# Layer-norm statistics taken inside the matmul pass, and input tiles reloaded inside the output loop, in a fused attention-projection + FFN kernel

## What was changed

The layer norm is split in two. `ln_prep` (statistics to scale and bias of a tile) is emitted in the last column block of every pass, right after the tile's last bn_stats, and leaves its results in one column per tile (`rstdt`, `nmbt`). `ln_apply` only applies them. At the end of a chunk, each output tile is followed at once by the load of the next chunk's tile into the same part of `xnat` and by its transposes; before, these came after all output tiles. Chunk 0's input is loaded ahead of the loop as before.

```diff
-        rstd = [sbuf("rstd0", [128, 1], F32), sbuf("rstd1", [128, 1], F32)]
-        nmb = [sbuf("nmb0", [128, 1], F32), sbuf("nmb1", [128, 1], F32)]
+        rstdt = sbuf("rstdt", [128, 8], F32)
+        nmbt = sbuf("nmbt", [128, 8], F32)
@@ nci_matmuls, after bn_stats of tile i
                 state["bank_free"][bk] = sV.n - 1
+                if nci == NNC - 1:
+                    ln_prep(i, i % 2)
@@
-        def ln_stats_apply(i, iset, evac_wait, write_out=None, t0=0):
-            lf = state["ln_free"][iset]
+        def ln_prep(i, iset):
+            lf = state["lnset_free"][iset]
+            st_v = sV.n
 
             @block.vector
-            def _(v, i=i, iset=iset, evac_wait=evac_wait, lf=lf):
-                if evac_wait:
-                    v.wait_ge(sV.h, evac_wait)
+            def _(v, i=i, iset=iset, lf=lf, st_v=st_v):
+                v.wait_ge(sV.h, st_v)
                 if lf is not None:
                     v.wait_ge(lf[0].h, lf[1])
                 sV.inc(v.bn_aggr(mv[iset][:, :],
...
-                sC.inc(sc.activation(rstd[iset][:, :], stdt[iset][:, :],
+                sC.inc(sc.activation(rstdt[:, i:i + 1], stdt[iset][:, :],
                                      AF.Exp, scale=-0.5))
...
-                sV.inc(v.tensor_scalar(nmb[iset][:, :], mv[iset][:, 0:1],
-                                       rstd[iset][:, 0:1], -1.0,
+                sV.inc(v.tensor_scalar(nmbt[:, i:i + 1], mv[iset][:, 0:1],
+                                       rstdt[:, i:i + 1], -1.0,
                                        ALU.mult, ALU.mult))
...
+        def ln_apply(i, write_out=None, t0=0, extra=None):
+            pd = state["prep_done"][i]
...
-                    sc.wait_ge(sV.h, ab_v)
+                    sc.wait_ge(sV.h, pd)
...
@@ main loop
+        input_chunk(0, t0s[0], chunk_sizes[0] // 128)
+        state["x1t_ready"] = sV.n
         for c, chunk in enumerate(chunk_sizes):
...
-            input_chunk(c, t0, nt)
-            x1t_in = state["x1t_ready"]
...
             for i in range(nt):
-                ap = ln_stats_apply(i, i % 2, attn_done_v)
-                x2t_i = transpose_tile(i, [(sC, ap[0])])
+                apv = ln_apply(i)
+                x2t_i = transpose_tile(i, [(sC, apv)])
                 router_tile(i, i % 2, x2t_i)
...
-            new_xnat_free = []
             for i in range(nt):
-                ln_stats_apply(i, i % 2, ffn_done_v, write_out=out, t0=t0)
-                new_xnat_free.append((sC, sC.n))
-            state["xnat_free"] = new_xnat_free
+                apv = ln_apply(i, write_out=out, t0=t0)
+                if i < nxt_nt:
+                    in_g = [None]
+
+                    @block.gpsimd
+                    def _(g, i=i, apv=apv, nt0=t0s[c + 1]):
+                        g.wait_ge(sC.h, apv)
+                        in_g[0] = gdma(
+                            g, xnat[:, i * D:(i + 1) * D],
+                            xin[nt0 + i * 128:nt0 + (i + 1) * 128, :])
+                    transpose_tile(i, [in_g[0]])
+            if nxt_nt:
+                state["x1t_ready"] = sV.n
```

More of the change, by code:

```diff
@@ L188, in build_program @@
             "ln_free": [None, None],
+            "lnset_free": [None, None],
+            "prep_done": [0] * 8,
             "rt_free": [None, None],
@@ L642, in _ @@
             @block.scalar
-            def _(sc, iset=iset, ve_v=ve_v):
+            def _(sc, i=i, iset=iset, ve_v=ve_v):
                 sc.wait_ge(sV.h, ve_v)
@@ L652, in _ @@
             @block.vector
-            def _(v, iset=iset, sq_v=sq_v):
+            def _(v, i=i, iset=iset, sq_v=sq_v):
                 v.wait_ge(sC.h, sq_v)
-                sV.inc(v.tensor_scalar(nmb[iset][:, :], mv[iset][:, 0:1],
-                                       rstd[iset][:, 0:1], -1.0,
+                sV.inc(v.tensor_scalar(nmbt[:, i:i + 1], mv[iset][:, 0:1],
+                                       rstdt[:, i:i + 1], -1.0,
                                        ALU.mult, ALU.mult))
-            ab_v = sV.n
-            applies = []
+            state["lnset_free"][iset] = (sV, sV.n)
+            state["prep_done"][i] = sV.n
+        def ln_apply(i, write_out=None, t0=0, extra=None):
+            pd = state["prep_done"][i]
             if write_out is not None:
@@ L670, in _ @@
                     @block.scalar
-                    def _(sc, i=i, iset=iset, ab_v=ab_v, qt=qt, ob=ob,
-                          of=of):
+                    def _(sc, i=i, pd=pd, qt=qt, ob=ob, of=of, extra=extra):
                         if qt == 0:
-                            sc.wait_ge(sV.h, ab_v)
+                            sc.wait_ge(sV.h, pd)
+                            if extra is not None:
+                                sc.wait_ge(extra[0].h, extra[1])
                         if of is not None:
@@ L679, in _ @@
                             xnat[:, i * D + qt * 1024:i * D + (qt + 1) * 1024],
-                            AF.Identity, bias=nmb[iset][:, 0:1],
-                            scale=rstd[iset][:, 0:1]))
+                            AF.Identity, bias=nmbt[:, i:i + 1],
+                            scale=rstdt[:, i:i + 1]))
                         sc.wait_ge(sC.h, sC.n)
@@ L688, in ln_stats_apply, with _ @@
                                 sSs[(gidx2[0] - 1) % NS].n)
-                    applies.append(sC.n)
             else:
                 @block.scalar
-                def _(sc, i=i, iset=iset, ab_v=ab_v):
-                    sc.wait_ge(sV.h, ab_v)
+                def _(sc, i=i, pd=pd, extra=extra):
+                    sc.wait_ge(sV.h, pd)
+                    if extra is not None:
+                        sc.wait_ge(extra[0].h, extra[1])
                     sC.inc(sc.activation(
@@ L696, in _ @@
                         xnat[:, i * D:(i + 1) * D],
[L697 to L701, removed]
+                        AF.Identity, bias=nmbt[:, i:i + 1],
+                        scale=rstdt[:, i:i + 1]))
+            return sC.n
         def router_tile(i, iset, x2t_ok):
@@ L855, in build_program @@
             ffn_done_v = sV.n
-            new_xnat_free = []
+            nxt_nt = (chunk_sizes[c + 1] // 128
+                      if c + 1 < len(chunk_sizes) else 0)
+            assert nxt_nt <= nt
             for i in range(nt):
-                ln_stats_apply(i, i % 2, ffn_done_v, write_out=out, t0=t0)
-                new_xnat_free.append((sC, sC.n))
-            state["xnat_free"] = new_xnat_free
+                apv = ln_apply(i, write_out=out, t0=t0)
[10 more added lines that the diff above has]
+                state["x1t_ready"] = sV.n
         fin = tuple((s, s.n) for s in (sHs + sGs + sSs) if s.n)
```

## The computation

```python
def reference(data, mask, weight, bias, Wb, bf, Wr, A, Bm):      # data 4 x 4096 x 4096
    # block-sparse projection: 32 x 32 blocks of weight are kept where the mask has any bit
    bm = mask.reshape(128, 32, 128, 32).sum(axis=(1, 3)) > 0
    w  = (weight.reshape(128, 32, 128, 32) * bm[:, None, :, None]).reshape(4096, 4096)
    x  = layernorm(data + data @ w.T + bias)                      # eps 1e-5, no gain
    # FFN: dense matmul plus a routed low-rank term (8 experts, rank 16, top 2)
    p  = softmax(x @ Wr.T); tp, ti = top_k(p, 2); tp /= tp.sum()
    g  = scatter(tp at ti)                                        # tokens x 8
    h  = einsum('ti,eri->ter', x, A)
    lora = einsum('ter,te,eor->to', h, g, Bm) * 2.0
    return layernorm(x + x @ Wb.T + bf + lora)
```

## Baseline

| What | us |
|---|---|
| Time, median of 3 runs (lowest, highest) | 3270.01 (3265.79, 3270.19) |
| Profiled execution, its own time | 3268.46 |
| Its span on the slowest core (core 5) | 3266.9 |
| Spans of all cores | 3228.8 to 3266.9 |
| Busy: TensorE, VectorE, ScalarE | 2402.0, 891.4, 405.6 |
| First layer norm of chunk 0, 946 to 1044 us: TensorE busy | 32.18 of 98 |
| Boundary of chunks 0 and 1, 1598 to 1732 us: TensorE busy | 45.14 of 134 |
| Boundary of chunks 1 and 2, 2563 to 2670 us: TensorE busy | 32.15 of 107 |
| Granted TensorE clock in these three; from 1732 to 1800 us | 0.58, 0.64, 0.64; 1.00 |

### Its profile

How to read it: one execution, slowest core, us unless ns; L and a number is a source line. 1 busy time by engine, 2 the same in 40 slices (tenths; PEclk the granted TensorE clock), 3 DMA queues, 4 the chain that set the end, 5 groups by cost and what they waited for, 6 DMA issues and landing times.

```text
span 3266.9 us, 49198 instructions; the slowest of 8 cores (3228.8 to 3266.9 us)
## 1 busy us (share of the span) xinstructions
PE 2402.0 (74%) x21109; PEld 1939.4 (59%) x21109; DVE 891.4 (27%) x1573; ACT 405.6 (12%) x417; POOL 90.7 (3%) x158
## 2 busy tenths in 40 slices
PE   1375665757664888888539999569999369968993
PEld 1254554545553776767428888448888258846883
DVE  1634445353433111111122222322222122232221
ACT  0011010110122212121220000110000210010002
POOL 2000000000000000000000000000000000000000
PEclk6587877878776999999769999779999689978997
DMA  9766575655420655556562323103333645522443
GB/s 102 124 138 125 115 150 100 137 111 124 105 53 1 139 125 126 137 115 148 150 162 81 107 81 107 54 1 104 83 102 85 167 146 147 147 80 77 137 134 130
DMA packets 264256, 364.00 MB, mean 111 GB/s; under 512 B 38626, under 2 KB 173794, under 8 KB 249570
## 3 DMA queue, kind: packets, MB, share of 16 engines
q1 hardware_dynamic: 204602, 207.66, 22.5%
q0 software_dynamic: 50224, 119.63, 22.3%
q10 hardware_dynamic: 9216, 33.56, 2.6%
HBM read 377.69 MB, written 102.76 MB: 147 GB/s over the span
## 4 chain that ended last, share of the span: by engine, by line
PE 68%; ACT 10%; DVE 7%; DMA 7%; issue 6%; ACTq 1%; POOL 0%; DVEq 0%; SPq 0%; POOLq 0%
PE pmm L469 58%; ACT wtb L436 6%; PE pmm L464 3%; DMA out<-outstg 3%; DVE wstg L402 2%; PE pT L592 2%; DVE bs2t L341 2%; ACT xnat L694 2%; ACT outstg L677 2%; DMA xnat<-xin 2%; PE pT L423 2%; DMA mstg<-mask 1%; PE pH L834 1%; PE pmm L478 1%; DMA wstg<-w 1%
## 5 line engine op out<-in xcount | busy, mean ns | idle before, releaser
L469 PE MATMUL pmm<-wtb,x1t 128*128 128x256 bf16 x16384 | 1927.0, 277 | 0.0
L469 PEld LDWEIGHTS pmm<-wtb,x1t 128*128 128x128 bf16 x16384 | 1585.8, 99 | 261.7 <-issue 2.7
L489 DVE SCALAR_TENSOR_TENSOR xnat<-pmm,xnat 128x256 bf16<-128x256 f32 x512 | 217.2, 424 | 1795.4 <-PE pmm L478 920.9
L436 ACT ACTIVATE wtb<-pT 128x1024 bf16<-128x1024 bf16 x256 | 247.6, 1022 | 1206.3 <-PE pT L423 1205.5
L592 PE MATMUL pT<-ident,xnat 128*128 128x128 bf16 x1024 | 106.7, 283 | 284.1 <-DVE x1t L603 105.5
L423 PE MATMUL pT<-ident,wstg 128*128 128x128 bf16 x2048 | 179.8, 246 | 152.3 <-DVE wstg L402 81.2
L592 PEld LDWEIGHTS pT<-ident,xnat 128*128 128x128 bf16 x1024 | 89.9, 129 | 300.5 <-issue 298.1
L423 PEld LDWEIGHTS pT<-ident,wstg 128*128 128x128 bf16 x2048 | 145.9, 111 | 185.6 <-issue 181.6
L493 DVE BATCH_NORM_STATS2 bnbt<-xnat 128x6 f32<-128x256 bf16 x512 | 218.6, 427 | 53.5 <-DVE xnat L489 0.9
L645 ACT ACTIVATE stdt<-vpe 128x1 f32<-128x1 f32 x32 | 6.5, 203 | 1412.3 <-DVE vpe L638 1404.7
L464 PE MATMUL pmm<-wtb,ones 1*128 1x256 bf16 x512 | 143.0, 279 | 51.8 <-ACT wtb L436 49.7
(11 more groups left out here) (54 smaller groups left out, 333.3 us busy)
## 6 DMA issues: line engine op xcount, KB each, us to landing
wts<-wtb SPq DMA_DIRECT2D x32, 2112.0 KB, 16.2
mstg<-mask POOLq DMA_DIRECT2D x32, 1024.0 KB, 10.2
wstg<-w POOLq DMA_DIRECT2D x32, 1024.0 KB, 10.0
wstg<-wb POOLq DMA_DIRECT2D x32, 1024.0 KB, 9.7
out<-outstg ACTq DMA_DIRECT2D x64, 512.0 KB, 3.0
xnat<-xin POOLq DMA_DIRECT2D x16, 1024.0 KB, 10.7
wstg<-am POOLq DMA_DIRECT2D x1, 1024.0 KB, 10.0
wstg<-bm POOLq DMA_DIRECT2D x8, 128.0 KB, 11.1
```

The costliest lines, as they stand in the source:

```text
L436: sC.inc(sc.activation(wtb[slw][:, :].rearrange("p (kt n) -> p kt n", n=NCW) [:, gp * 8:(gp + 1) * 8, sub * 128:sub * 128 + 128], pT[kk][: ...
L469: mm = t.matmul(pmm[bk][:, 0:NCW], x1t[:, kt * maxchunk + i * 128: kt * maxchunk + (i + 1) * 128], wtb[sl][:, kt * NCW:(kt + 1) * NCW], st ...
L489: sV.inc(v.scalar_tensor_tensor(sl_ap, pmm[bk][:, 0:NCW], 1.0, sl_ap, ALU.mult, ALU.add))
```

## A guess before measuring

The prediction took the time lost between passes, where tiles wait on VectorE's order, as what the change could shorten, the passes keeping their pace. Gains of 66 + 13 + 3 + 2 = 84 us gave 3186 us, range 3168 to 3203 us.

## Measured

Change in run time: -2.5%.

| | before | after |
|---|---|---|
| Time, median of 10 runs, us | 3269.32 | 3192.48 |
| Ratio (95% interval) | | 0.9751 (0.974 to 0.9763) |
| Profiled execution, its own time | 3268.46 | 3189.98 |
| Its span, slowest core | 3266.9 (core 5) | 3188.4 (core 7) |

A forecast was written before the change was run, and what follows sets the result against it.

The forecast's parts named there:

- Layer norm between the passes: Between attention and FFN pass: period falls from 15.5 to about 10.4 us, 5.1 us less in 5 + 5 + 3 periods, 66 us.
- the first normalization of each gap: Between attention and FFN pass: gains nothing, as the statistics of all tiles precede it on ScalarE.
- Boundary of chunks 1 and 2: Second chunk boundary: pass can begin some 5 us after tile 3's input lands, near 2636 us and not 2649.3, 13 us.
- Boundary of chunks 0 and 1: First boundary: only statistics between output tiles go, about 1 us each, most perhaps returning as output DMA waits, 3 us.
- The last output: Last output, at the kernel's end: loses the same statistics between output tiles as the first boundary, 2 us.
- The passes: Inside the matmul passes: TensorE has its weights and keeps its pace; nothing moved costs more than a free VectorE slot.
- The rival: Passes: less idle time before them lowers TensorE's granted clock, 4% over some 2100 us, 3270 us; chance of same time 0.03.
- The sum: Whole kernel: 66 + 13 + 3 + 2 = 84 us faster, so 3186 us.

## Afterwards

### Why the prediction was right

The main cause is the order of VectorE's instructions between the attention and the FFN pass. Before, the statistics of a tile stood on VectorE behind the complete router of the tile before, and the normalization on ScalarE waited for them, so transposes, router and normalization of the tiles ran one after another, 15.5 us a tile. With the statistics ahead of the router the normalization of the next tile waits only for the router's exp on ScalarE, and a tile takes 10.4 us. The three gaps between the passes shrank from 119.6, 110.5 and 73.2 us to 93.2, 85.1 and 56.8 us, 68 of the 81 us measured. With only this part of the change made, the kernel took 0.9792 of the time before, and its gaps were the same 93.2, 85.1 and 57.0 us.

The order can be read in the trace of the kernel before (core 5). The data of tile 1's bn_aggr had been ready since the end of the pass at 947.9 us, yet it runs at 964.35, behind `wselt`, the last step of tile 0's router:

```profile
964.21 0.21 DVE L774 COPY wselt<-pWT 8x128 bf16<-8x128 bf16 x1 [0.52 <-PE pWT L767]
964.35 0.56 DVE L635 BATCH_NORM_AGGREGATE mv<-bnbt 128x2 f32<-128x96 f32 x1
...
966.18 3.80 ACT L694 ACTIVATE xnat<-xnat,nmb,rstd 128x4096 bf16<-128x4096 bf16 x1 [0.41 <-DVE nmb L655]
```

Point by point:

- **Layer norm between the passes: 13 periods of 5.1 us, forecast 66 us, measured 68 us.** The period fell from 15.5 to 10.4 us (medians over the cores), as forecast. Making the next normalization wait for the last router step again, with nothing else changed, brought it to 13.9 us and took 44.8 us back. So of the 5.1 us, 3.4 are the normalization running beside the router's small steps, and the other 1.7 are the statistics themselves. The forecast gave the first normalization of each gap no gain. It did gain a little: it starts 2.6 us after the last matmul, where it started 3.0 to 3.4 us after it. Where the statistics stand, as long as it is ahead of the router, does not matter: taken one tile ahead in the layer norm loop and not in the matmul pass, they gave gaps within 0.4 us and a ratio of 0.9763 (0.9743 to 0.9783), beside 0.9751 (0.974 to 0.9763) with all of them in the pass.
- **Boundary of chunks 1 and 2: the pass starts soon after the last input lands, forecast 13 us, measured 11.9 us.** The copies of the transposed input stood on VectorE behind the statistics of all six output tiles, and those behind the outputs on ScalarE. Now the transposes follow each input as it lands. The input itself did not come sooner: tile 3's was issued 61.4 us after the pass's last matmul before and 62.1 us after (medians), but the pass starts 16.4 us after that issue in place of 29.5. With the output side left as it was and only the attention side changed, this boundary stayed at 91.4 us. The two kernels that kept this output side and altered only the layer norm between the passes had 76.9 and 77.0 us here, 13.6 and 13.5 us less than before, so the 1 us missing from the forecast is no more than the scatter between runs.
- **Boundary of chunks 0 and 1: only the statistics between output tiles go, forecast 3 us, measured 1.8 us.** Here the sixth input was already the last thing to come, and it still is. The statistics that left ScalarE's stream came back almost whole as waits for output DMAs: these grew by 6.2 us at this boundary, and from 97.8 to 122.9 us over the span of the slowest core. The last output gained 1.1 us where 2 were forecast, for the same reason (its waits grew by 4.6 us).
- **The passes.** They were to keep their pace, and the FFN passes of chunks 1 and 2, behind their shortened gaps, took 376.4 and 250.9 us in both kernels, at a granted clock of 1.00, the higher of TensorE's two levels (2.4 GHz). The rival, in which shorter idle stretches cost 4% in the passes, did not come. A small loss of clock did, clearly in one place: the attention pass of chunk 2 took 1.4 us more. Before, all 8 cores took 243.9 us for it, at 1.00 from the start. After, three cores still did, and on the other five, with 245.3 to 245.7 us, the granted clock in its first 20 us was 0.90 to 0.93. Before, TensorE transposed nearly all of four tiles just ahead of this pass (112 of 128 transposes between 2636.9 and 2648.2 us, core 5); after, it sat idle for 12.4 us and then transposed one tile in 3.8 us (core 7). In the kernel with this boundary left as it was, again no core lost clock here. That the missing work ahead of the pass is the cause, and not the outputs still being written beside it, was not isolated.
- **The sum.** The gaps and the end together lost 83 us (84 forecast), in part because small misses cancel: two more between the passes, three less at the boundaries and the end. The other stretches grew by 4.6 us together, which leaves the 78.5 us by which the slowest core's span fell. The first of these, 2.1 us up to the end of the first pass, is most likely the run: over the four other kernels of this study, which don't touch its weight preparation either, that stretch lies between 940.6 and 943.0 us.

The diff moves two things, and only one of them acts. Moving the reload into the output loop does nothing once the statistics are out of that loop: outputs are on ScalarE, loads on GpSimd, and transposes and copies on TensorE and VectorE. Written with the reload put back behind the loop, the program gives every engine the same instructions with the same waits in the same order, so that kernel was not run. With the statistics still in the loop the move is harmful: the reload moved alone made the kernel 75 us slower (ratio 1.0229), since the statistics of the next output tile then wait for a load of some 10 us and its transposes, 25.3 us from one load to the next in place of about 15.

The Trainium skill, Perfetto Trace Analysis, section "Tensor Engine Instruction (MATMUL, LD_WEIGHTS)", states that "ACT/DVE/GPSIMD are strict FIFO". The traces agree: before the change a bn_aggr whose data had been ready since the end of the pass ran only after the router of the tile before it, and its tile was normalized 15.5 us after the previous one.

What stays open is how much of the remaining 10.4 us a tile could still go. The exp of the router stands ahead of the next apply on ScalarE, and an order with the apply first was not tried.

### What to carry to other kernels

Where several engines work tile by tile and every engine keeps its program order, look in the timeline for a small instruction whose data are ready early but which stands behind another tile's long chain; moving 2 us of statistics ahead of a router gave 5.1 us a tile, two thirds of it from the overlap that they had blocked. Moving two stages together can hide that one of them does nothing, or even harms alone, so compare the order on each engine before crediting a part. An engine relieved of work ahead of a stream that waits for DMAs gains little: at the first boundary 6.2 us came back as longer waits, and 1.8 us were gained.

### What the runs showed of the hardware that was not expected

Writing a tile's output (four quarters of 512 KB) takes about 8.2 us at the end of the kernel after, where nothing is loaded: consecutive applies of the chain there are 4.11 us apart with a second quarter between each two, so four quarters take twice that (8.2 to 8.7 us over the cores). This is the pace with two staging buffers, each filled again only when its quarter has landed.

```profile
3166.20 1.25 ACT outstg L684
...
3170.30 1.25 ACT outstg L684
...
3174.41 1.24 ACT outstg L684
```

A load of the next chunk's tile with no further output started beside it took 8.6 to 11.6 us, median 9.4 (the reload moved alone, all cores; the last quarter of an output is still landing when it starts). Where the kernel after runs both, a tile of the first boundary took 15.3 us from issue to issue (median; 14.9 in the lines below, 1666.61 - 1651.76), against some 17.7 us for the two one after another. One wait for an output DMA in these lines is 7.61 us, and the longest of the span is 8.3:

```profile
1651.76 0.53 POOL L94 DMA_DIRECT2D xnat<-xin  x1 [14.86 <-ACT outstg L684]
...
1662.95 1.24 ACT L684 ACTIVATE outstg<-xnat,nmbt,rstdt 128x1024 f32<-128x1024 bf16 x1 [7.61 <-DMA out<-outstg]
...
1666.61 0.53 POOL L94 DMA_DIRECT2D xnat<-xin  x1 [14.32 <-ACT outstg L684]
```

So running the two streams together saves about a seventh over running them in turn, and six tiles at this pace make 92 of the first boundary's 107 us. Whether other sizes or queues would share better was not tried.
